# Layer norm rows of a stage made in the stage ahead of it, weight parts made by GpSimd there, and half of the experts' rows combined inside the next stage

## The diff under test

The normalised rows have one buffer for the whole kernel (`xn_all`), which the attention stages use for other tiles in between. The moments, root and rows of a stage's layer norm are made in the stage ahead: both halves in the embedding, the first half in each projection, and the first half of layer 1's qkv at the end of the experts' block. GpSimd makes both parts of the qkv weights, of layer 0 in the embedding and of layer 1 in the first projection. The combining block is gone: VectorE combines the first half in the experts' block as its loads land. The second half is loaded in layer 1's qkv stage and combined there by VectorE, one tile after each unit of the first half, while TensorE and ScalarE take q/k units and v tiles in turn. The helpers `ln_scalar`, `ln_low_parts` and `ln_tensor` move to another place and stay as they are.

```diff
@@ -141,6 +141,13 @@
         mv = sb("mv", [P, NT, 2])
         sd = sb("sd", [P, NT])
         rsd = sb("rsd", [P, NT])
+        gap = sb("gap", [P, 4, NT])
+
+        xn_all = sb("xn_all", [P, NT, D])
+        wq_hl = [sb(f"wq_hl{n}", [P, KC, 3 * D], F32R) for n in range(2)]
+
+        def normed(b):
+            return xn_all[:, b * TB:(b + 1) * TB, :]
 
...
+        def ln_moments(dve, n, b):
+
+            dve.wait_ge(xn_done, reach(TB * (n - B + 1)))
+            for t in range(TB):
+                dve.wait_ge(st_done, 1 + TB * n + t + 1)
+                nc.vector.bn_aggr(mv[:, b * TB + t, :], stats[:, b * TB + t, :]).then_inc(mv_done, 1)
+
+        def ln_rows(dve, n, b):
+            part = slice(b * TB, (b + 1) * TB)
+            dve.wait_ge(sd_done, 1 + n + 1)
+            nc.vector.reciprocal(rsd[:, part], sd[:, part]).then_inc(rsd_done, 1)
+            dve.wait_ge(rsd_done, 1 + n + 1)
+            for t in range(TB):
+                w = b * TB + t
+                nc.vector.tensor_scalar(xn_all[:, w, :], h[:, w, :], mv[:, w, 0:1], rsd[:, w:w + 1],
+                                        ALU.subtract, ALU.mult).then_inc(xn_done, 1)
+
+        def ln_deviation(act, n, b):
+            act.wait_ge(mv_done, 1 + TB * (n + 1))
+            nc.scalar.activation(sd[:, b * TB:(b + 1) * TB], mv[:, b * TB:(b + 1) * TB, 1], ACT.Sqrt,
+                                 bias=eps_sb[:]).then_inc(sd_done, 1)
...
+        wq_hi, wq_lo = sem("wq_hi"), sem("wq_lo")
+
+        def weight_parts(pool, layer):
+            nc.gpsimd.tensor_copy(wq_hl[0][:], wqkv_sb[layer][:]).then_inc(wq_hi, 1)
+            pool.wait_ge(wq_hi, 1 + layer + 1)
+            nc.gpsimd.tensor_tensor(wq_hl[1][:], wqkv_sb[layer][:], wq_hl[0][:].bitcast(F32),
+                                    ALU.subtract).then_inc(wq_lo, 1)
...
+                    pool.wait_ge(w_in["qkv0"], 1 + 16)
+                    weight_parts(pool, 0)
...
                         nc.vector.bn_stats(stats[:, t, :], h[:, t, :]).then_inc(st_done, 1)
+                        if t % TB == TB - 1:
+                            ln_moments(dve, t // TB, t // TB)
+                    for b in range(B):
+                        ln_rows(dve, b, b)
...
+                    ln_deviation(act, 0, 0)
                     act.wait_ge(alpha_ps, 1 + 1)
                     nc.scalar.activation(alpha2[:], ps[:, 0, 0:D], ACT.Copy).then_inc(alpha_row, 1)
                     for n in range(len(W_BLOCKS) // 4):
+                        if n == 2:
+                            ln_deviation(act, 1, 1)
...
-        def ln_vector(dve, n, b, xn, known=True):
-            ln_moments(dve, n, b, known)
-            ln_rows(dve, n, b, xn)
...
+        def load_rows_back(sp, b, dst):
+            rows_of = y_rows[0:2 * NT * P, :].rearrange("(k n p) d -> k p n d", k=2, p=P)
+            for x in range(TB // 2):
+                for k in range(2):
+                    sp.dma_start(dst[:, 2 * x:2 * x + 2, k, :],
+                                 rows_of[k, :, b * TB + 2 * x:b * TB + 2 * x + 2, :]
+                                 ).then_inc(back[b * TB // 2 + x], 16)
+
+        def add_rows(dve, t, rows_):
+
+            dve.wait_ge(back[t // 2], 32)
+            for k in range(2):
+                if k:
+                    dve.wait_ge(comb_done, 1 + 2 * t + 1)
+                nc.vector.scalar_tensor_tensor(h[:, t, :], rows_[:, t % TB, k, :], gap[:, 2 + k, t:t + 1], h[:, t, :],
+                                               ALU.mult, ALU.add).then_inc(comb_done, 1)
+
+        def row_moments(dve, t):
+            dve.wait_ge(comb_done, 1 + 2 * (t + 1))
+            nc.vector.bn_stats(stats[:, t, :], h[:, t, :]).then_inc(st_done, 1)
+
         def qkv_phase(layer, v_all, stacks):
             with ExitStack() as scope:
-                xn = sb(f"xn{layer}", [P, TB, D], scope=scope)
                 x_hl = [sb(f"qkv_x{layer}{n}", [P, KC, NT * P], F32R, scope=scope) for n in range(2)]
-                w_hl = [sb(f"qkv_w{layer}{n}", [P, KC, 3 * D], F32R, scope=scope) for n in range(2)]
+                w_hl = wq_hl
...
+                rows_back = stacks[:, 2].rearrange("p a j t -> p (a j t)").bitcast(F32).rearrange(
+                    "p (n k d) -> p n k d", n=TB, k=2)
                 block = scope.enter_context(nc.Block())
...
-                    ln_vector(dve, n0, 0, xn)
                     ln_low_parts(dve, n0, x_hl, 0)
-                    ln_vector(dve, n0 + 1, 1, xn, known=(layer == 0))
-                    remainders(0)
+                    if layer == 0:
+                        remainders(0)
+                    else:
+                        for u in range(NF):
+                            remainders(0, [u])
+                            add_rows(dve, TB + u, rows_back)
+                            if u >= 1:
+                                row_moments(dve, TB + u - 1)
+                        row_moments(dve, NT - 1)
+                        ln_moments(dve, n0 + 1, 1)
+                        ln_rows(dve, n0 + 1, 1)
                     ln_low_parts(dve, n0 + 1, x_hl, 1)
                     remainders(1)
 
                 @block.gpsimd
                 def _(pool):
-                    pool.wait_ge(wq_hi, 1 + layer + 1)
-                    nc.gpsimd.tensor_tensor(w_hl[1][:], wqkv_sb[layer][:], w_hl[0][:].bitcast(F32),
-                                            ALU.subtract).then_inc(wq_lo, 1)
                     for b in range(B):
                         m = b + m0
...
-                    ln_deviation(act, n0, 0)
+                    transposed(0)
                     if layer == 0:
-                        act.wait_ge(w_in["qkv0"], 1 + 16)
+                        qk_high(0)
+                        transposed(1)
+                        v_out(0)
                     else:
-                        act.wait_ge(w_in["rest"], 1 + 16 * 8)
-                    nc.scalar.activation(w_hl[0][:], wqkv_sb[layer][:], ACT.Copy).then_inc(wq_hi, 1)
-                    transposed(0)
-                    ln_deviation(act, n0 + 1, 1)
-                    qk_high(0)
-                    transposed(1)
-                    v_out(0)
+                        for u in range(NF):
+                            qk_high(0, [u])
+                            v_out(0, [u])
+                        ln_deviation(act, n0 + 1, 1)
+                        transposed(1)
                     qk_high(1)
                     v_out(1)
 
                 @block.tensor
                 def _(pe):
-                    def qk(b):
+                    def qk(b, units=range(NF)):
                         m = m0 + b
                         pe.wait_ge(xlo_done, 1 + 4 * (m + 1))
-                        for u in range(NF):
+                        for u in units:
                             qk, f, c = u // 4, u // 2 % 2, u % 2
 
...
-                    ln_tensor(pe, n0, xn)
+                    ln_tensor(pe, n0, normed(0))
                     pe.wait_ge(wq_lo, 1 + layer + 1)
-                    qk(0)
-                    ln_tensor(pe, n0 + 1, xn)
-                    v(0)
+                    if layer == 0:
+                        qk(0)
+                        ln_tensor(pe, n0 + 1, normed(1))
+                        v(0)
+                    else:
+                        for u in range(NF):
+                            qk(0, [u])
+                            v(0, [u])
+                        ln_tensor(pe, n0 + 1, normed(1))
                     qk(1)
                     v(1)
 
                 @block.sync
                 def _(sp):
+                    if layer:
+                        load_rows_back(sp, 1, rows_back)
                     for b in range(B):
                         m = m0 + b
@@ -670,10 +718,10 @@
             assert NU % NP == 0
             with ExitStack() as scope:
                 probs = sb("soft_probs", [P, NP, 2, 512], scope=scope)
-                soft = sb("soft", [P, 3, 2, 512], scope=scope)
+                soft = xn_all[:, 0:12, :].rearrange("p (n t) d -> p n (t d)", n=3).rearrange("p n (a q) -> p n a q", a=2)
                 vg = sb("vg0", [P, 3, TB, 4, 32], scope=scope)
                 oT = sb("oT0", [P, 512], scope=scope)
-                o_sb = sb("o_sb", [P, 2, 512], scope=scope)
+                o_sb = xn_all[:, 12:16, :].rearrange("p (n t) d -> p n (t d)", n=2)
...
+                    ln_deviation(act, 4 * layer + 2, 0)
 
                 @block.vector
                 def _(dve):
@@ -851,13 +900,21 @@
 
                             dve.wait_ge(proj_done, 1 + NT * layer + t)
                             nc.vector.bn_stats(stats[:, t - 1, :], h[:, t - 1, :]).then_inc(st_done, 1)
...
+                        if t == TB + 1:
+                            ln_moments(dve, 4 * layer + 2, 0)
+                        if t == TB + 4:
+                            ln_rows(dve, 4 * layer + 2, 0)
+
+                if layer == 0:
+                    @block.gpsimd
+                    def _(pool):
```

(144 more changed lines are left out.)

24 lines of the change are left out of this document (removed).

## What the kernel has to compute

```python
h = W0[ids] @ W1 * mask * 16
h = h + attn0(layernorm(h))      # 16 heads of 16, softplus(scores)**2, causal, normalised; projection + bias
h = h + experts(layernorm(h))    # 8 experts, top 2 with softmax weights: out += oe * cw[:, e:e+1]
h = h + attn1(layernorm(h))      # 16 heads of 16, causal softmax; projection
h = h + mlp(layernorm(h))        # 256 -> 1024 -> 256, binarised weights, gelu

def layernorm(x, eps=1e-5):
    m = mean(x, -1); v = var(x, -1)
    return (x - m) / sqrt(v + eps)
```

## Baseline

| what | us |
|---|---|
| device time, median of 3 | 1160.43 |
| the profiled execution, its time and its span | 1162.45, 1160.7 |
| end of embedding to first q/k product (layer 0) | 58.6 to 70.06 |
| last GpSimd scatter of the experts to first q/k product (layer 1) | 665.2 to 702.31 |
| first q/k product of layer 1 to that of its second half | 702.31 to 727.42 |
| last statistics of projection 0 to the end of the experts' transposes | 497.99 to 506.92 |
| last statistics of projection 1 to the first product of the MLP | 1077.69 to 1086.15 |
| one load of 256 KB of experts' rows, from issue to landing, median | 5.6 |
| one `rest` operation of VectorE, one `bn_stats` | 0.69, 0.41 |

### Its profile

The page is one execution under the profiler, slowest core; times in us unless marked ns, Lnnn a source line. Parts: engine busy times, 40 slices in busy tenths (PEclk is TensorE's granted clock), DMA queues, the critical chain, the costliest instruction groups (busy, mean ns, idle before and its releaser), DMA issues. The chain is left out here.

```text
span 1160.7 us, 17619 instructions
## 1 busy us (share of the span) xinstructions
PE 901.3 (78%) x5479; PEld 505.4 (44%) x5479; DVE 815.1 (70%) x1442; ACT 658.1 (57%) x869; POOL 509.8 (44%) x433
## 2 busy tenths in 40 slices
PE   5978667767677676764999807878999899988598
PEld 4856222222222222562666506624444344436487
DVE  0562899999999999466777666288777677723744
ACT  2544888988988988321333233305555455573664
POOL 5055788888888888203666455540000000000400
PEclk9979677787977777775999957859999999999899
DMA  5326830340440000083222242670343124000001
GB/s 202 117 74 198 110 55 1 55 55 0 54 54 0 0 1 1 1 297 138 82 88 87 65 145 97 188 98 2 56 56 56 22 37 56 2 2 1 1 23 51
DMA packets 46314, 76.19 MB, mean 66 GB/s; under 512 B 7648, under 2 KB 28384, under 8 KB 45856
## 3 DMA queue, kind: packets, MB, share of 16 engines
q1 hardware_dynamic: 41216, 60.80, 24.2%
q0 software_dynamic: 5024, 14.42, 4.0%
HBM read 53.11 MB, written 21.89 MB: 65 GB/s over the span
## 5 line engine op out<-in xcount | busy, mean ns | idle before, releaser
L568 PE MATMUL ps<-stacks 96*128 96x512 bf16 (+7 forms) x768 | 222.8, 368 | 111.1 <-DVE soft_probs L751 95.7
L777 POOL TENSOR_TENSOR soft_probs<-soft_probs 128x1024 f32<-128x1024 f32 x144 | 272.3, 1893 | 52.7 <-DVE soft_probs L751 52.4
L1476 DVE TENSOR_REDUCE mx<-ps 128x1 f32<-128x512 f32 (+3 forms) x384 | 183.9, 547 | 63.0 <-PE ps L1412 54.9
L1459 ACT ACTIVATE probs<-ps 128x1024 f32<-128x1024 f32 (+2 forms) x160 | 148.2, 938 | 124.4 <-PE ps L572 93.6
L741 DVE TENSOR_SCALAR soft<-ps 128x1024 f32<-128x1024 f32 x144 | 174.1, 1210 | 16.8 <-PE ps L572 13.9
L568 PEld LDWEIGHTS ps<-stacks 96*128 96x128 bf16 (+1 forms) x768 | 74.0, 105 | 250.0 <-DVE soft_probs L751 180.6
L751 DVE TENSOR_TENSOR soft_probs<-ps,soft 128x1024 f32<-128x1024 f32 x144 | 175.6, 1220 | 6.5 <-ACT soft L725 5.6
L723 ACT ACTIVATE soft<-soft 128x1024 f32<-128x1024 f32 x144 | 151.9, 1055 | 30.2 <-DVE soft L741 26.4
L725 ACT ACTIVATE soft<-soft 128x1024 f32<-128x1024 f32 x144 | 152.2, 1057 | 4.6
L1409 PE MATMUL ps<-stacks 96*128 96x512 bf16 (+3 forms) x384 | 116.6, 355 | 16.1 <-DVE mx L1476 10.4
L597 PE MATMUL ps<-soft_probs,vg 128*32 128x512 f32 (+3 forms) x768 | 109.4, 669 | 15.1 <-ACT oT L605 10.5
(11 more groups left out here) (203 smaller groups left out, 1406.1 us busy)
## 6 DMA issues: line engine op xcount, KB each, us to landing
stacks<-qk_parts SPq DMA_DIRECT2D x192, 128.0 KB, 5.9
qk_parts<-splits SPq DMA_DIRECT2D x32, 384.0 KB, 2.7
ew<-in_expert_w SPq DMA_DIRECT2D x8, 768.0 KB, 10.1
eb<-in_expert_b SPq DMA_DIRECT2D x1, 3072.0 KB, 20.3
raw_w<-in_w SPq DMA_DIRECT2D x2, 1024.0 KB, 9.8
x_rows<-ffn_xn SPq DMA_DIRECT2D x2, 1024.0 KB, 5.4
ffn_xT<-y_rows SPq DMA_DIRECT2D x8, 256.0 KB, 5.6
ew<-y_rows SPq DMA_DIRECT2D x8, 256.0 KB, 5.9
```

Source lines behind the costliest of these rows:

```text
L568: last = nc.tensor.matmul(ps[:, first_bank + bank, col:col + cols], stack[0:rows_, 1, j, i * P:(i + 1) * P], stack[0:rows_, 0, j, q0:q0 + ...
L777: nc.gpsimd.tensor_tensor(pr, pr, pr, ALU.mult).then_inc(sq_done, 1)
L1459: nc.scalar.activation(units.filled(probs[:, s % NP], s), units.filled(ps[:, 2 * (s % 2):2 * (s % 2) + 2, :], s), ACT.Exp).then_inc(p_done, 1)
L1476: nc.vector.reduce_max(dst, ps[:, MAX_BANKS[w % 3], 0:keys], AX.X).then_inc(am_done, 1)
```

## On the chip

Run time went down by 1.3%.

The kernel after takes 1146.12 us (median of 11 runs, 1139.5 to 1152.73); the kernel before takes 1160.62 us over the same 11 rounds (1157.72 to 1165.17). The ratio is 0.9873, interval 0.9855 to 0.9891: 14.5 us faster.

A forecast was written before the change was run, and what follows sets the result against it. Chains across stages, not one engine, were taken to bound the kernel. Experts to second attention -5.5, embedding to first attention -3.5 and projections +0.5 summed to -8.5 us; 1151.5 us was expected, between 1144 and 1158.

The forecast's parts named there:

- Handover, ahead of the products: Experts to second attention: VectorE combines eight tiles as loads land, so the products start at about 692.5, 10 us sooner.
- Given back in the next half: Second attention's first half: combining the other half between units makes it 30 against 25.1 us, so 5 us go back.
- Embedding: Embedding to first attention: stage starts 2.2 us later but needs 5.3 us to the products, about 66.5, -3.5 us.
- Projections: Both projections: first half's moments and rows lengthen each, next stage shorter by about as much; together 0 to +1 us.
- VectorE has no slack there: In the two projections: moments and rows of the first half, 0.64 + 0.2 + 2.67 us, lengthen each.
- The way to the other side: Second attention's first half: VectorE beside GpSimd's casts takes 4 us a unit, the half lasts 40 us; about 1165 us.

## Afterwards

### Why the prediction's direction and range held and its sum was 6 us short

The forecast was 1151.5 us, from 1144 to 1158; 1146.12 us was measured, 14.5 us less than before where the forecast's sum was 8.5. The direction and the places were right; three of the four terms were too small, and one had the wrong sign.

**The main cause.** VectorE no longer stands behind GpSimd; that is about 10 of the 14.5 us. Making the qkv weights' parts in an earlier stage alone took the kernel from 1160.9 us (the kernel before, in the same rounds) to 1155.1, 5.9 us less, and eight row operations of VectorE from 5.8 to 2.67 us in each of two stages. In the combining, VectorE takes 1.24 us a tile instead of 1.73, because GpSimd no longer adds beside it, and the eight tiles 10.0 us instead of 13.8. With GpSimd additions put beside it the 1.73 us were back, and the time from first addition to finished rows rose by 4.3 us.

The rest is the handover from experts to second attention. Combining starts 3.6 us after the first load is issued, not 9.6, since it no longer stands in a block of its own that waits until all sixteen loads are issued. Half of the tiles are combined in the next stage, whose first half is 2.1 us longer for it. By the traces these terms make 5.9 + 3.8 + 6.0 - 2.1 = 13.6 us. With all of the combining put back the kernel took 1154.4 us instead of 1146.1; with both halves combined by VectorE ahead of the second attention it took 1151.5. Layer norm made ahead in the embedding and in the projections is worth 1.4 and 1.5 us by the timed runs, which do not separate either from nothing.

**Handover, ahead of the products: 10 us forecast, 12.9 measured.** The start of the combining was taken at 5.6 us after the first issue, which is the median landing of loads out of sixteen queued; the first two loads, all that the first tiles wait for, were used after 3.6 us. That is 2.0 us. The tiles took 10.0 us instead of 10.5, and block change, moments and transposes 9.1 instead of 9.7. Of the 12.9 us 3.2 are the weight parts, which the forecast had in its numbers but did not name: it took the rows at their undisturbed length.

**Given back in the next half: 5 us forecast, 2.1 measured.** This is the largest miss. (The forecast's own numbers, 10 us gained and 5 given back, leave 5 us; it carried 5.5 into its sum.) A unit was taken at 2.7 us: VectorE's operations at their whole lengths, two additions at the 0.7 us that they took beside GpSimd, and waits. In the trace each operation begins before the one ahead of it has ended, and the additions take 0.61 us each: from start to start `rest` is 0.61 us, the two additions 1.14 and `bn_stats` 0.37, together 2.12. TensorE needs just as long for one unit of q/k and one v tile: over 14.73 us it had no gap, while VectorE was busy for 14.08. So the additions fit beside TensorE's work, and the eight units were through after 19.0 us instead of 21.5. The rest of the half is a tail in which TensorE mostly waits, from the last addition through normalising and transposing to the products: 8.2 us, as forecast (8.3).

**Embedding: 3.5 us forecast, about 4.1 measured** (5.1 in the trace, 1.0 of it an earlier embedding). Two errors partly cancel here, which is luck. Without that 1.0 us the next stage began at 62.1 us, 0.9 later than the 61.2 expected, but it needed 3.9 us to the product instead of 5.3. The sixteen transposes took 1.94 us with the clock granted in full; with the rows put back into the stage they took 3.68 us at a granted clock of 0.50. That difference of 1.7 us is as large as all that rows made ahead bring to this stage (1.4 us).

**Projections: a cost of half a microsecond forecast for both, a gain of about 1 us each in the traces.** The step that failed is "VectorE has no slack there". Its operations came every 0.87 us a tile, but the addition was held by TensorE's output. With tiles waiting after the rows, it took 0.66 us each and won back a part of the 3.5 us. With the norm put back the kernel took 1147.6 us, a difference that the timed runs do not separate from nothing.

**The way to the other side**, that beside GpSimd's casts VectorE would need 4 us a unit, did not come: 2.12 us.

The Trainium skill, SBUF — State Buffer, section "SBUF: two separate sides", says that VectorE, in a 2-port mode or with two inputs in SBUF, and GpSimd share one pair of SBUF ports, that it is an exclusive lock and not a split of bandwidth, and that whoever comes second waits for the whole instruction. The traces agree: one row operation took 3.57 us beside a subtraction of 3.54 us that had begun 0.12 us earlier, while its neighbours took 0.41 (in which mode it ran, no view shows); multiply-adds with two inputs in SBUF took 0.83 us in the median beside GpSimd's additions instead of 0.485; and `bn_stats`, with a single input from SBUF, kept its 0.41 us beside GpSimd's additions. The same section says that engines and DMA do not slow each other on SBUF; VectorE's 1.24 us a tile, with sixteen loads queued as with eight, agrees.

### What to carry to other kernels

Before splitting work between VectorE and GpSimd in the same stretch, look at the longest duration of VectorE's operations there, not at their mean: if it equals a GpSimd instruction, move that instruction to a stretch where VectorE does not wait for it, which was worth 5.9 us here for two subtractions. When work is moved behind the start of the next stage, count it from start to start and not by whole lengths, compare it with the pace of the other engines there, and count the tail that remains in front of the next products; here, against the kernel that combined both halves ahead, 11.1 us left the front and 5.6 us came back. Take the first landing of a burst of loads, and not its median, for what waits only for the first.

### What the runs showed of the hardware

Beside a GpSimd stream, dependent VectorE multiply-adds fall into step with it: with GpSimd additions starting every 0.87 us, a tile of two multiply-adds took 1.73 us, and 1.24 us without them.

TensorE's first work after a pause cost differed by the granted clock: the same sixteen transposes took 1.94 us at 1.00 and 3.65 us at 0.50, the same six products 1.62 us at 1.00 and 2.90 us at 0.50. The pause ahead does not order the cases by itself: the transposes ran at 1.00 after 3.0 us without work (end of the embedding in the kernel after), at 0.50 after 3.6 us (its MLP stage), at 0.54 after 21.2 us (its second attention), and at 0.50 after 28.0 us (the kernel with GpSimd beside the combining). Behind the last two the products ran at 1.00 and at 0.50.

In the kernel with GpSimd additions beside the combining 2.8 us passed from the end of the last row operation to the next block, where 0.3 us passed in the kernel after. GpSimd's `DRAIN` at the block's end lasted until 687.1 us, 6.4 us beyond its last addition. In the kernel after, in the same block and without additions, it took 7.6 us and ended at 664.2 us, unnoticed behind VectorE's work. What GpSimd does in that time is open. The times of the kernel with the additions spread over 12.8 us, those of the kernel after over 13.2.
